# Routed experts of a layered network: TensorE's 72 tiles written out, with constant waits on the products and a tile's addresses worked out together

## The chip, the cores and the metric

The kernel runs on one NeuronCore of a Trainium2 chip. The core has five engines that run on their own and meet only through semaphores: TensorE (PE in the profile), VectorE (DVE), ScalarE (ACT), GpSimd (POOL), and SyncE (SP), which issues transfers. TensorE's work comes as pairs: a load of the stationary operand (LDWEIGHTS, engine PEld) and a product (MATMUL, engine PE). Each engine has a sequencer, which takes its instructions in order, does register arithmetic and branches itself, and hands the rest to the engine; where the profile shows a sequencer's own work, the engine's name ends in q (PEldq). The metric is the time of one execution on the device, in microseconds.

## The reference: what is computed

4096 tokens of width 256 pass through two layers, each with a residual. The change is in the routed part of the first layer:

```python
probs = softmax(x @ Wr); topk_w, topk_idx = top_k(probs, 2)     # 8 experts, 2 for each token
topk_w = topk_w / sum(topk_w)
g = x @ Wg[e]; u = x @ Wu[e]                                    # 256 -> 176, for each expert e
y = (silu(g) * u) @ Wd[e]                                       # 176 -> 256
out = sum over the token's two experts of topk_w * y
```

Only the two chosen experts of a token are computed. The other parts (two dense layers with adapters before each routed part, and the second layer's experts) are in phases of their own, which the change leaves as they are.

## The kernel before

**Three phases.** `phase_1` computes the first adapter layer and the routing, `phase_2` the routed experts of the first layer, `phase_3` gathers their results and does the second layer. Each phase is a block: all engines meet at its end.

**Phase 2.** The (token, expert) pairs are sorted by expert into `NT` = 72 tiles of 128 rows, a tile with one expert. GpSimd gathers a tile's rows by an indirect transfer into `xg` (8 places). For tile n TensorE does four things:

- `turn_x`: two transposes of 128x128 into `px` (L921). ACT then splits `px` into a rounded part `xh` and DVE the rest `xl` (L990, L1024).
- `gate_up`: 6 products of 352 columns into `pg` (L106, L107, L108 in `mm3`, which makes one product of full precision out of three). ACT and DVE make the hidden values `hid` (L995, L1028).
- `turn_hidden`: two transposes into `ph` (L941). ACT splits off `hh` (L1000), DVE the rest `hl` (L1033, semaphore `h_lo`).
- `down`: 6 products of 256 columns into `py`, the last 3 of them over 48 rows. DVE copies `py` to `yb` (L1039), SP stores it.

**Order on TensorE.** In a step n the order is `gate_up(n)`, `turn_x(n+2)`, `down(n-2)`, `turn_hidden(n-1)`. So `down` of a tile comes one step after its `turn_hidden`, with the next `gate_up` and one `turn_x` between them.

**The loop.** `over_turns` writes the first turn of 8 steps out, puts the next 7 turns into a loop of the engine (`Fori`, line 877) and writes the last one out. In the loop n depends on the loop's register, so each `wait_ge` waits for a register's value, and the sequencer works out that value first. The products' addresses depend on the tile's expert: a turn's 8 experts are packed in one number in `turn_experts`, which `value_load` (L958) reads into a register; at the start of a turn in the loop it is read twice (for the turn, and for the turn before, whose last two tiles `down` still has to do). From the number the expert is `// 8**j % 8`, and an address is worked out right ahead of the product that uses it.

**Waits.** `reach(eng, sem, value)` is a `wait_ge`; `reach_then` adds, in the loop, an increment of a counter. `phase_1` and `phase_3` have many products whose wait is a constant: there the instruction of the product carries it, as order's rows show for `p_pd<-p_hl` of phase 1 (`[waits p1_h_lo]`, L106) and for `p_pm<-p_at_col` (L490).

Of the kernel before, what the change touches and what calls it, by code (L numbers as in the profile page):

```python
# [8 lines left out]
P = 128  # L9
B, S, D = 128, 32, 256  # L10
# [5 lines left out]
KD = D // P  # L16
E = 8
# [3 lines left out]
IM = 176  # L21
IMR = IM - P
# [22 lines left out]
BLKM = KD * 2 * IM + D  # L45
# [797 lines left out]
def phase_2(nc, A, big, signals):  # L843
# [4 lines left out]
    with ExitStack() as memory:  # L848
# [41 lines left out]
        with nc.Block() as block:  # L890
# [22 lines left out]

            @block.tensor
            def _(pe):
                def turn_x(n, j):

                    pe.wait_ge(x_in[j % RX], 16 * (n // UNROLL + 1) if isinstance(n, int) else j_turn(n, j))
                    reach_then(pe, x_lo, n - 1, pe_passed)
                    for k in range(KD):  # L920
                        last = pe.transpose(px[j % 2][:, k * P:(k + 1) * P], xg[:, j % RX, k * P:(k + 1) * P], ident[:, :])  # L921
                    last.then_inc(x_turned, 1)

                def j_turn(n, j):
                    return (turn_of[0] + j // UNROLL + 1) * 16

                def gate_up(n, j, expert):
                    pe.wait_ge(x_lo, n + 1)
                    reach(pe, hu_done, n - 1)
                    for k in range(KD):  # L930
                        last = mm3(pe, pg[j % 2][:, 0:2 * IM],
                                   (xh[:, j % R4, k * P:(k + 1) * P], xl[:, j % R4, k * P:(k + 1) * P]),
                                   tuple(a[:, bass.ds(expert * BLKM + k * 2 * IM, 2 * IM)] for a in (mh, ml)),
                                   k == 0, k == KD - 1)
                    last.then_inc(gu_done, 1)

                def turn_hidden(n, j):
                    pe.wait_ge(hu_done, n + 1)
                    reach_then(pe, h_lo, n - 1, pe_passed)
                    for k in range(2):  # L940
                        last = pe.transpose(ph[j % 2][:, k * P:(k + 1) * P], hid[:, j % R4, k * P:(k + 1) * P], ident[:, :])  # L941
                    last.then_inc(h_turned, 1)

                def down(n, j, expert):
                    pe.wait_ge(h_lo, n + 1)
                    reach(pe, y_taken, n - 1)
                    out, s = py[j % 2][:, 0:D], j % R4
                    mm3(pe, out, (hh[:, s, 0:P], hl[:, s, 0:P]),
                        tuple(a[:, bass.ds(expert * BLKM + KD * 2 * IM, D)] for a in (mh, ml)), True, False)
                    mm3(pe, out, (hh[0:IMR, s, P:2 * P], hl[0:IMR, s, P:2 * P]),  # L950
                        tuple(a[:, bass.ds(expert * D, D)] for a in (dwh, dwl)), False, True).then_inc(y_done, 1)

                turn_of = [0]

                def body(i, first, last):
                    turn_of[0] = i
                    def word(turn):
                        return nc.tensor.value_load(big["turn_experts"][0:1, bass.ds(turn, 1)],  # L958
                                                    min_val=0, max_val=E ** UNROLL - 1)


                    def expert(j):
                        return words[int(j < 0)] // E ** (j % UNROLL) % E

                    words = [word(i), None]
                    for j, n in steps(i, first, last):
                        if runs(j, 0, first, last):
                            gate_up(n, j, expert(j))
                        if runs(j, -2, first, last):
                            turn_x(n + 2, j + 2)  # L970
                        if runs(j, 2, first, last):
                            if first and j == 2:
                                pe.wait_ge(down_lo, 1)
                            if not first and j == 0:
                                words[1] = word(i - 1)
                            down(n - 2, j - 2, expert(j - 2))
                        if runs(j, 1, first, last):
                            turn_hidden(n - 1, j - 1)

                turn_x(0, 0)  # L980
                turn_x(1, 1)
                pe.wait_ge(hid_zero, 1)
                over_turns(pe, body)

            @block.scalar
            def _(act):
# [1052 lines left out]
```

## Time and profile before

| what | value |
|---|---|
| runs of before | 1305.4, 1305.9, 1311.0 us; median 1305.9 |
| profiled execution: its own time, its span | 1309.1 us, 1307.3 us |
| busy: PE, PEld, DVE, ACT, POOL | 92%, 73%, 54%, 34%, 33% of the span |
| mean granted clock of TensorE | 0.961 of full speed |
| phase 2: first product of a tile, last product of `py` | 520.2 us, 718.9 us |

The span is from the first to the last instruction; the time around it in the profiled execution is 1309.1 - 1307.3 = 1.8 us. A product's record is laid over the one before, since products are pipelined: what counts for the pace is how far the starts lie apart, not the duration. An engine's idle time is counted between such records, so short delays of a start don't show as idle.

### The profile page before, as it was taken

Reading aid. Unit: us, or ns where it says so; the run is one execution under the profiler, and the core shown is the slowest. Engines: PE = TensorE matmul, PEld = TensorE weight load, DVE = VectorE, ACT = ScalarE, POOL = GpSimd, SP = SyncE. Lnnn points to the kernel's source line nnn. Section 1 sums busy time; section 2 is a strip of 40 time slices with the busy share of each in tenths; the row PEclk is TensorE's granted clock in tenths of the full one; section 3 lists DMA queues with packets and bytes.
Section 4 is the critical chain, followed back from the end, with each engine's and each line's share of the span. In section 5 each row is a group of like instructions: output and inputs, shape, how many; then the busy total and the mean of one; then the engine's idle time right before and its main releaser. Section 6 shows DMA issues by size and latency. Waiting matters only on the chain. (4 is left out here: it accounts for less than half of the span.)

```text
span 1307.3 us, 19305 instructions
## 1 busy us (share of the span) xinstructions
PE 1196.3 (92%) x5842; PEld 956.0 (73%) x5843; DVE 705.8 (54%) x1533; ACT 442.4 (34%) x871; POOL 437.6 (33%) x454
## 2 busy tenths in 40 slices
PE   6999999999999973999999158999999999999997
PEld 5787878787787862878787136787878787878776
DVE  4436353443636346555555125767676767665653
ACT  4332323223232321333333124434343535343421
POOL 0213222232313222655552313434334343332222
PEclk9999999999999995999999578999999999999999
DMA  5010000001010002443442302020202020200010
GB/s 200 1 46 30 21 29 25 25 25 37 13 45 13 26 1 64 118 125 115 123 116 81 103 16 65 17 81 17 81 17 82 14 84 19 83 25 33 1 33 17
DMA packets 52147, 67.47 MB, mean 52 GB/s; under 512 B 5819, under 2 KB 44497, under 8 KB 52049
## 3 DMA queue, kind: packets, MB, share of 16 engines
q1 hardware_dynamic: 45569, 49.00, 11.8%
q0 software_dynamic: 6528, 17.83, 4.8%
q8 instruction: 28, 0.46, 0.1%
q14 instruction: 22, 0.18, 0.0%
HBM read 44.79 MB, written 22.02 MB: 51 GB/s over the span
## 5 line engine op out<-in xcount | busy, mean ns | idle before, releaser
L825 POOL TENSOR_TENSOR p_hl<-p_s,p_hh 128x512 fp32r<-128x512 f32 x64 | 84.1, 1315 | 351.4 <-ACT p_hh L583 351.4
L674 DVE TENSOR_TENSOR p_s<-p_s,p_pair 128x512 f32<-128x512 f32 x64 | 44.0, 687 | 151.3 <-ACT p_s L578 150.2
L1831 POOL TENSOR_TENSOR p_cl<-p_s,p_ch 128x512 fp32r<-128x512 f32 (+1 forms) x48 | 69.0, 1438 | 169.0 <-ACT p_ch L1545 169.0
L578 ACT ACTIVATE p_s<-p_pair 128x512 f32<-128x512 f32 x64 | 38.3, 598 | 233.7 <-PE p_pair L108 233.7
L1691 DVE TENSOR_TENSOR p_s<-p_s,p_pair 128x512 f32<-128x512 f32 (+1 forms) x96 | 65.2, 684 | 93.6 <-ACT p_s L1540 90.4
L1831 POOL TENSOR_TENSOR p_ml<-p_mx,p_mh 128x512 fp32r<-128x512 f32 (+1 forms) x48 | 66.5, 1387 | 111.7 <-ACT p_mh L1550 111.7
L106 PE MATMUL p_pair<-w_xl,w_wh 128*128 128x512 f32 x256 | 102.5, 400 | 0.0
L107 PE MATMUL p_pair<-w_xh,w_wl 128*128 128x512 f32 x256 | 101.6, 397 | 0.0
L108 PE MATMUL p_pair<-w_xh,w_wh 128*128 128x512 f32 x256 | 101.6, 397 | 0.0
L1540 ACT ACTIVATE p_s<-p_pair 128x512 f32<-128x512 f32 (+1 forms) x96 | 57.2, 596 | 107.1 <-PE p_pair L108 106.6
L1852 POOL DMA_INDIRECT w_xraw<-y,p_places x64 | 66.1, 1033 | 79.6 <-DVE p_xc L1646 66.3
L1698 DVE TENSOR_TENSOR p_s<-p_s,p_wv 128x512 f32<-128x512 f32 x96 | 80.1, 847 | 3.9 <-ACT p_wv L1533 1.5
L106 PE MATMUL p_pair<-p_ul,w_wh 128*128 128x512 f32 x192 | 78.2, 407 | 3.4 <-DVE p_s L1691 3.4
L1092 POOL DMA_INDIRECT p_xg<-h,p_tokens x72 | 71.1, 988 | 27.5 <-POOL p_tokens L1088 12.2
L106 PE MATMUL p_pair<-p_yl,w_wh 128*128 128x512 f32 x176 | 72.0, 409 | 4.0 <-DVE p_s L1691 4.0
L107 PE MATMUL p_pair<-p_uh,w_wl 128*128 128x512 f32 x192 | 75.1, 391 | 0.0
L108 PE MATMUL p_pair<-p_uh,w_wh 128*128 128x512 f32 x192 | 74.8, 390 | 0.0
L107 PE MATMUL p_pair<-p_yh,w_wl 128*128 128x512 f32 x176 | 70.1, 398 | 0.0
L108 PE MATMUL p_pair<-p_yh,w_wh 128*128 128x512 f32 x176 | 69.8, 397 | 0.0
L106 PE MATMUL p_pg<-m_ml,w_xh 128*128 x144 | 54.0, 375 | 5.2 <-issue 3.6
L106 PE MATMUL p_pf<-w_wl,p_mh 128*128 128x256 f32 x192 | 58.1, 303 | 0.0
L108 PEld LDWEIGHTS p_pair<-w_xh,w_wh 128*128 128x128 f32 x256 | 48.3, 189 | 11.6
(322 smaller groups left out, 3234.4 us busy)
## 6 DMA issues: line engine op xcount, KB each, us to landing
y<-p_yb SPq DMA_DIRECT2D x72, 128.0 KB, 1.7
p_stage<-w SPq DMA_DIRECT2D x36, 121.5 KB, 2.4
w_xraw<-xT SPq DMA_DIRECT2D x8, 512.0 KB, 3.6
h<-p_rows SPq DMA_DIRECT2D x8, 512.0 KB, 3.2
p_xc<-x SPq DMA_DIRECT2D x8, 512.0 KB, 4.5
x<-p_xc SPq DMA_DIRECT2D x8, 512.0 KB, 3.0
p_yo<-x SPq DMA_DIRECT2D x8, 512.0 KB, 3.9
out<-p_yo SPq DMA_DIRECT2D x8, 512.0 KB, 3.0
```

Of the source, the lines that this page charges most:

```text
L106: pe.matmul(out, wh, xl, start=start, stop=False, skip_group_check=True)
L107: pe.matmul(out, wl, xh, start=False, stop=False, skip_group_check=True)
L108: return pe.matmul(out, wh, xh, start=False, stop=stop, skip_group_check=True)
L578: nc.scalar.activation(s[:, c % 2, :], pair[c % 2][0][:, :], ACT.Silu).then_inc(s_done, 1)
L674: nc.vector.tensor_tensor(s[:, c % 2, :], s[:, c % 2, :], pair[c % 2][1][:, :], ALU.mult).then_inc(h_done, 1)
L825: nc.gpsimd.tensor_tensor(hl[:, c % RING, :], s[:, c % 2, :], hh[:, c % RING, :], ALU.subtract).then_inc(h_lo, 1)
L1092: nc.gpsimd.indirect_dma_start(xg[:, j, :], None, A["h"], bass.IndirectOffsetOnAxis(ap=tokens[half][:, place:place + 1], axis=0)).then_inc ...
L1540: nc.scalar.activation(s[r(c), c % 2, i, :], up_gate(c)[0], ACT.Silu).then_inc((s0_done, s1_done)[i], 1)
L1691: V.tensor_tensor(sv, sv, up_gate(c)[1], ALU.mult).then_inc((m0_done, m1_done)[i], 1)
L1698: V.tensor_tensor(sv, sv, wv[r(c), q, i, :], ALU.mult).then_inc((c0_done, c1_done)[i], 1)
L1831: nc.gpsimd.tensor_tensor(out, a, b, ALU.subtract).then_inc(sem, 1)
L1852: nc.gpsimd.indirect_dma_start(yg[:, b, k, :], None, A["y"], bass.IndirectOffsetOnAxis(ap=places[:, at:at + 1], axis=0)).then_inc(y_in[b], 16)
```

## The change

TensorE's part of phase 2 is written out for all 72 tiles, so that every wait is for a constant. Four waits are dropped, since another wait implies them: `turn_x` for `x_lo` n-1, `gate_up` for `hu_done` n-1, `turn_hidden` for `h_lo` n-1, `down` for `y_taken` n-1 (with them go the counter's increments). `of_expert` works out all of a tile's addresses at the tile's start, ahead of `gate_up`. The number with a turn's experts is read once a turn, at a fixed address. The other engines keep their loops.

```diff
-                def turn_x(n, j):
-                    pe.wait_ge(x_in[j % RX], 16 * (n // UNROLL + 1) if isinstance(n, int) else j_turn(n, j))
-                    reach_then(pe, x_lo, n - 1, pe_passed)
+                def turn_x(n):
+                    pe.wait_ge(x_in[n % RX], 16 * (n // RX + 1))
...
-                def gate_up(n, j, expert):
+                def gate_up(n, weights):
                     pe.wait_ge(x_lo, n + 1)
-                    reach(pe, hu_done, n - 1)
...
-                                   tuple(a[:, bass.ds(expert * BLKM + k * 2 * IM, 2 * IM)] for a in (mh, ml)),
-                                   k == 0, k == KD - 1)
+                                   weights[k], k == 0, k == KD - 1)
...
-                def turn_hidden(n, j):
+                def turn_hidden(n):
                     pe.wait_ge(hu_done, n + 1)
-                    reach_then(pe, h_lo, n - 1, pe_passed)
...
-                def down(n, j, expert):
+                def down(n, weights):
                     pe.wait_ge(h_lo, n + 1)
-                    reach(pe, y_taken, n - 1)
...
+                def of_expert(e):
+                    at, rest = e * BLKM, e * D
+                    up = [tuple(a[:, bass.ds(at + k * 2 * IM, 2 * IM)] for a in (mh, ml)) for k in range(KD)]
+                    low = [tuple(a[:, bass.ds(at + KD * 2 * IM, D)] for a in (mh, ml)),
+                           tuple(a[:, bass.ds(rest, D)] for a in (dwh, dwl))]
+                    for both in up + low:
+                        for a in both:
+                            pe.lower_ap(a)
+                    return up, low
...
-                over_turns(pe, body)
+                chosen = {}
+                for n in range(NT + 2):
+                    if n < NT:
+                        if n % UNROLL == 0:
+                            experts = word(n // UNROLL)
+                        chosen[n] = of_expert(experts // E ** (n % UNROLL) % E)
+                        gate_up(n, chosen[n][0])
+                    if n + 2 < NT:
+                        turn_x(n + 2)
+                    if n >= 2:
+                        if n == 2:
+                            pe.wait_ge(down_lo, 1)
+                        down(n - 2, chosen[n - 2][1])
+                    if 1 <= n <= NT:
+                        turn_hidden(n - 1)
```

**Place one: TensorE where a turn begins.** Before, from the loop's head to the first product of `gate_up` (ISA and REGISTER_ALU are the sequencer's register work, p2_ stands for phase 2's semaphores):

```order
L877 ISA
L958 TENSOR_LOAD w_turn_experts
L958 ISA x2
L928 ISA
L93 REGISTER_ALU [waits p2_x_lo]
L106 ISA [waits p2_hu_done]
L106 MATMUL p_pg<-m_ml,w_xh 128x352
```

Now, from the last products of the turn before to the same product:

```order
L934 MATMUL p_ph<-w_ident_f,p_hid 128x128 [waits p2_hu_done]
L934 MATMUL p_ph<-w_ident_f,p_hid 128x128
L944 TENSOR_LOAD w_turn_experts
L944 ISA x2
L954 ISA x3
L106 MATMUL p_pg<-m_ml,w_xh 128x352 [waits p2_x_lo]
```

The branch and the loop's register are gone, and the wait stands on the product itself. The three address instructions of the tile stand behind the read. The second read of a turn, ahead of `down`, is gone too.

**Place two: TensorE in a tile in the middle of a turn, from `turn_x` through `down`.** Before:

```order
L921 MATMUL p_px<-w_ident_f,p_xg 128x128 [waits p2_x_in3,p2_x_lo]
L921 MATMUL p_px<-w_ident_f,p_xg 128x128
L106 ISA [waits p2_y_taken,p2_h_lo]
L106 MATMUL p_py<-m_ml,p_hh 128x256
L107 REGISTER_ALU
L107 MATMUL p_py<-m_mh,p_hl 128x256
L108 MATMUL p_py<-m_mh,p_hh 128x256
L106 ISA
L106 MATMUL p_py<-p_dwl,p_hh 128x256
L107 REGISTER_ALU
```

Now:

```order
L920 MATMUL p_px<-w_ident_f,p_xg 128x128 [waits p2_x_in3]
L920 MATMUL p_px<-w_ident_f,p_xg 128x128
L106 MATMUL p_py<-m_ml,p_hh 128x256 [waits p2_h_lo]
L107 MATMUL p_py<-m_mh,p_hl 128x256
L108 MATMUL p_py<-m_mh,p_hh 128x256
L106 MATMUL p_py<-p_dwl,p_hh 128x256
L107 MATMUL p_py<-p_dwh,p_hl 128x256
L108 MATMUL p_py<-p_dwh,p_hh 128x256
L934 MATMUL p_ph<-w_ident_f,p_hid 128x128 [waits p2_hu_done]
```

The wait for `h_lo` moved from a register instruction of the sequencer to the first product of `py`, and no register work stands between the products.

## Rows read from the trace of the kernel before

**Rows 1.** Busy time of one turn: window, width, engines' busy us, clock, DMA share, GB/s

```profile
562.90:584.59 21.69, 20.89 (x129) 17.66 (x129) 12.35 (x33) 7.71 (x24) 12.39 (x19) 1.00 0.40 120
```

**Rows 2.** Waits of PE over the whole span: us in total, times, longest

```profile
PE p_pg L106 <- issue: 3.6, 8, 0.5
PE p_py L106 <- issue: 2.3, 7, 0.4
```

**Rows 3.** Timeline of one step: start us, us, engine, line, operation, names, idle before

```profile
568.40 0.44 PE L941 MATMUL p_ph<-w_ident_f,p_hid 128*128 128x128 f32 x2
568.88 0.37 ACT L1000 CAST p_hh<-p_ph 128x256 fp32r<-128x256 f32 x1 [1.05 <-PE p_ph L941]
569.29 0.42 DVE L1033 TENSOR_TENSOR p_hl<-p_ph,p_hh 128x256 fp32r<-128x256 f32 x1 [0.35 <-ACT p_hh L1000]
...
569.65 0.38 PE L921 MATMUL p_px<-w_ident_f,p_xg 128*128 128x128 f32 x2
569.85 0.19 PEld L106 LDWEIGHTS p_py<-m_ml,p_hh 128*128 128x128 f32 x1
...
570.94 0.44 PE L941 MATMUL p_ph<-w_ident_f,p_hid 128*128 128x128 f32 x2
```

**Rows 4.** Timeline of the last tiles, where neither gate_up nor turn_x is left

```profile
713.40 0.44 PE L941 MATMUL p_ph<-w_ident_f,p_hid 128*128 128x128 f32 x2
...
714.28 0.42 DVE L1033 TENSOR_TENSOR p_hl<-p_ph,p_hh 128x256 fp32r<-128x256 f32 x1 [0.35 <-ACT p_hh L1000]
714.84 0.19 PEld L106 LDWEIGHTS p_py<-m_ml,p_hh 128*128 128x128 f32 x1 [1.24 <-issue]
```

**Rows 5.** Timeline of phase 1: a load whose product carries the wait

```profile
505.07 0.41 DVE L714 TENSOR_SCALAR p_at_col<-p_cb,p_col,p_number 128x256 fp32r<-128x256 bf16 x1
505.53 0.29 PEld L490 LDWEIGHTS p_pm<-p_at_col,p_at_row 128*128 128x128 f32 x1 [0.23 <-DVE p_at_col L714]
```

**Rows 6.** Tile px: one transpose's product alone (min/median/max ns)

```profile
L921 PE MATMUL p_px<-w_ident_f,p_xg x144: 270/272/477, 517.0 to 707.2; 128*128 128x128 f32 x144
```

**Rows 7.** Timeline of a turn's start: py's load ahead, then the two late loads

```profile
582.53 0.19 PEld L106 LDWEIGHTS p_py<-m_ml,p_hh 128*128 128x128 f32 x1
...
584.58 0.19 PEld L106 LDWEIGHTS p_pg<-m_ml,w_xh 128*128 128x128 f32 x1 [0.74 <-issue]
...
586.33 0.19 PEld L106 LDWEIGHTS p_py<-m_ml,p_hh 128*128 128x128 f32 x1 [0.54 <-issue]
```

**Rows 8.** TensorE's sequencer at that turn's start, by line: ns min/median/max, first to last start

```profile
L877 PEldq COMPARE_BRANCH  x1: 218/218/218, 583.2 to 583.2; - x1
L877 PEldq FUSED_REGOPS  x1: 50/50/50, 583.5 to 583.5; - x1
L958 PEldq TENSOR_LOAD <-w_turn_experts x1: 297/297/297, 583.6 to 583.6; - x1
L958 PEldq FUSED_REGOPS  x1: 157/157/157, 583.9 to 583.9; - x1
L106 PEldq FUSED_REGOPS  x1: 117/117/117, 584.4 to 584.4; - x1
```

**Rows 9.** Phase 2's begin: a load that waits for a gather, and the sequencer's next instruction

```profile
517.89 0.29 PEld L921 LDWEIGHTS p_px<-w_ident_f,p_xg 128*128 128x128 f32 x2 [0.61 <-DMA p_xg<-h,p_tokens]
...
L958 PEldq TENSOR_LOAD <-w_turn_experts x1: 495/495/495, 517.9 to 517.9; - x1
```

**Rows 10.** Tile py: its first product, all 72 tiles (ns, first and last start)

```profile
L106 PE MATMUL p_py<-m_ml,p_hh x72: 366/380/574, 526.5 to 717.4; 128*128 x72
```

**Rows 11.** Timeline of phase 1, PE: the second product carries a wait that is met

```profile
445.39 0.40 PE L108 MATMUL p_pair<-p_xah,w_wh 128*128 128x512 f32 x1
445.63 0.39 PE L106 MATMUL p_pd<-p_hl,w_wh 128*128 128x512 f32 x1
```

**Rows 12.** DMA queues in 900 to 1000 us: TensorE's instructions in phase 3

```profile
q8 instruction: 3, 0.05, 0.2%
```

**Rows 13.** Sequencer instructions of L106, L107 in the loop, 541.1 to 692.9 us

```profile
L106 PEldq FUSED_REGOPS  x224: 46/46/178, 541.3 to 692.8; - x112
```

More of the change, by code:

```diff
@@ L915, in _ @@
             def _(pe):
-                def turn_x(n, j):
-                    pe.wait_ge(x_in[j % RX], 16 * (n // UNROLL + 1) if isinstance(n, int) else j_turn(n, j))
-                    reach_then(pe, x_lo, n - 1, pe_passed)
+                def turn_x(n):
+                    pe.wait_ge(x_in[n % RX], 16 * (n // RX + 1))
                     for k in range(KD):
-                        last = pe.transpose(px[j % 2][:, k * P:(k + 1) * P], xg[:, j % RX, k * P:(k + 1) * P], ident[:, :])
+                        last = pe.transpose(px[n % 2][:, k * P:(k + 1) * P], xg[:, n % RX, k * P:(k + 1) * P], ident[:, :])
@@ L922, in turn_x @@
                     last.then_inc(x_turned, 1)
-                def j_turn(n, j):
-                    return (turn_of[0] + j // UNROLL + 1) * 16
-                def gate_up(n, j, expert):
+                def gate_up(n, weights):
                     pe.wait_ge(x_lo, n + 1)
-                    reach(pe, hu_done, n - 1)
                     for k in range(KD):
-                        last = mm3(pe, pg[j % 2][:, 0:2 * IM],
-                                   (xh[:, j % R4, k * P:(k + 1) * P], xl[:, j % R4, k * P:(k + 1) * P]),
-                                   tuple(a[:, bass.ds(expert * BLKM + k * 2 * IM, 2 * IM)] for a in (mh, ml)),
-                                   k == 0, k == KD - 1)
+                        last = mm3(pe, pg[n % 2][:, 0:2 * IM],
+                                   (xh[:, n % R4, k * P:(k + 1) * P], xl[:, n % R4, k * P:(k + 1) * P]),
+                                   weights[k], k == 0, k == KD - 1)
@@ L935, in gate_up @@
                     last.then_inc(gu_done, 1)
-                def turn_hidden(n, j):
+                def turn_hidden(n):
                     pe.wait_ge(hu_done, n + 1)
-                    reach_then(pe, h_lo, n - 1, pe_passed)
                     for k in range(2):
-                        last = pe.transpose(ph[j % 2][:, k * P:(k + 1) * P], hid[:, j % R4, k * P:(k + 1) * P], ident[:, :])
+                        last = pe.transpose(ph[n % 2][:, k * P:(k + 1) * P], hid[:, n % R4, k * P:(k + 1) * P], ident[:, :])
@@ L942, in turn_hidden @@
                     last.then_inc(h_turned, 1)
-                def down(n, j, expert):
+                def down(n, weights):
                     pe.wait_ge(h_lo, n + 1)
-                    reach(pe, y_taken, n - 1)
[L947 to L978, printed above, removed]
@@ L980, in _, with word @@
-                turn_x(0, 0)
-                turn_x(1, 1)
-                pe.wait_ge(hid_zero, 1)
-                over_turns(pe, body)
+                    out, s = py[n % 2][:, 0:D], n % R4
+                    mm3(pe, out, (hh[:, s, 0:P], hl[:, s, 0:P]), weights[0], True, False)
+                    mm3(pe, out, (hh[0:IMR, s, P:2 * P], hl[0:IMR, s, P:2 * P]), weights[1], False, True).then_inc(y_done, 1)
+                def word(turn):
+                    return nc.tensor.value_load(big["turn_experts"][0:1, turn:turn + 1], min_val=0, max_val=E ** UNROLL - 1)
@@ new lines, in _ @@
+                turn_x(0)
+                turn_x(1)
+                pe.wait_ge(hid_zero, 1)
+                chosen = {}
[13 more added lines that the diff above has]
+                        turn_hidden(n - 1)
```

## The prediction

> **What bounds the kernel now.** I read the stage first, then one step of it, then a turn's start. Phase 2's steps fill the stretch from the first product of `py` at 526.5 us to the last tile's at 717.4, which is 190.9 us for 71 steps, 2.69 each [rows 10]. One turn of 8 steps takes 21.69 us at full clock, with PE busy 20.89 of it, PEld 17.66, DVE 12.35, ACT 7.71 and GpSimd 12.39 [rows 1]. So TensorE looks full, and the page's waits give it only 3.6 + 2.3 = 5.9 us of idle time that nothing released, over the whole program [rows 2]. But its records overlap, so a start that comes late hides in them. The starts tell more.
>
> In the middle of a turn a step takes 570.94 - 568.40 = 2.54 us [rows 3]. Follow it: the transposes of `ph` start at 568.40; ACT starts `hh` at 568.88; DVE makes `hl` from 569.29 to 569.71; the first load of `py` starts at 569.85; the next `ph` at 570.94. The five parts are 0.48, 0.41, 0.42, 0.14 and 1.09, and their sum is the step. This ring closes on itself. Is the ring the bound, or does TensorE only happen to be there at the time? The last tiles decide: there neither `gate_up` nor `turn_x` is left, TensorE has nothing to do after `ph`, and yet from `ph` to `py`'s load it is 714.84 - 713.40 = 1.44 us, as 569.85 - 568.40 = 1.45 in a full step, with the same 0.14 behind `hl`'s end at 714.70 [rows 3, 4]. **The ring sets the step.**
>
> TensorE's own work is just inside it. The transposes of `px` start at 569.65 and their two records end 0.38 later, while one takes 0.27 [rows 3, 6]; so the second starts 0.11 after the first, at 569.76, and a load that is ready starts with the product ahead of it. `py`'s load could start at 569.76 instead of 569.85: 0.09 us of slack. By its own work TensorE's step is 2.54 - 0.09 = 2.45.
>
> Eight steps of 2.54 are 20.32, but the turn takes 21.69: 1.37 more. It lies at the turn's start, where the load of `gate_up` comes at 584.58 after 0.74 us of idle and that of `py` at 586.33 after 0.54 [rows 7]. There the sequencer is the bound: from the branch at 583.2 it goes through branch (0.22), loop register (0.05), read of the experts (0.30), its unpacking (0.16), waits' values and the addresses (0.12) [rows 8]. Those shown add up to 0.84 of the 1.38 to the load; three short ones not shown and a gap of some 0.055 at each instruction are the rest. The second read ahead of `down` does the same again. Over all 71 steps: 190.9 - 71 x 2.54 = 10.6 us, for 8 turn starts 1.3 each.
>
> **The change, part by part.**
>
> *Wait on the product.* Before, `h_lo` is waited for by a register instruction of the sequencer, whose work (0.046 us in most cases, up to 0.178 [rows 13]) and hand-over come after the release: 0.14 us from `hl`'s end to the load [rows 3, 4]. Now the product carries it. What that takes is shown in phase 1: DVE's `p_at_col` ends at 505.48, the load that waits for it starts at 505.53, 0.05 us [rows 5]. So the ring loses 0.14 - 0.05 = 0.09 and by rounding of the rows perhaps 0.08: I take 0.08, a ring of 2.46. TensorE's own 2.45 is then as good as equal. The bounds are 0 (the product's wait is no quicker with a register address) and 0.09 (TensorE's own work). For 71 steps: 71 x 0.08 = 5.7 us, bounds 0 and 6.4. Behind this product on TensorE's queue are the rest of `py` and the next `ph`, for which ACT waits in the ring; they all move up with it.
>
> *Turn starts.* The branch, the loop register, the waits' register values and the second read go. One read stays, with the unpacking, and three address instructions of up to 6 operations. Does it still hold up `gate_up`? I count from the release of `h_lo`, at which the sequencer stands (next part). Before: release at 582.53 - 0.14 = 582.39, branch at 583.2, load at 584.58: 2.19 us [rows 7, 8]. Ahead of the branch stood six instructions of register work and waits between the products of `py` and `ph`, at about 0.1 each with their gaps, 0.6 of the 0.8; they go, and 0.2 is left for handing on 16 loads and products. Then the read with its unpacking and check, 0.30 + 0.16 + 0.02 + 3 gaps = 0.64; then three address instructions, the first like the costliest seen (0.18), two at 0.06, and 3 gaps: 0.46. With the wait's own 0.05 that is 1.35 us. TensorE wants the load 0.05 + 1.09 + 0.17 = 1.31 after the release (0.17 is the pair of transposes of `ph`). So 0.04 late, and as these are small differences I take 0.1 for a turn. The bounds are 0 and 0.5 (each address instruction at 0.18, and the read at the 0.50 of the first one [rows 9]). 8 turn starts now cost 8 x 0.1 = 0.8 us in place of 10.6: 9.8 us saved, bounds 6.6 and 10.6.
>
> *Address work in the middle of a turn.* 3 instructions with gaps, 0.46 us, after 0.2 for handing on: `gate_up` is ready 0.7 after the release and wanted at 1.31. Costed at nothing; its cover is the 1.09 us of `py`. It would show from 0.6 us more.
>
> *The dropped waits.* All four are met long before in each step of the rows, and cost the sequencer 0.1 each at places where it stands still afterwards at `h_lo` anyway. Nothing beside what is counted above.
>
> *How far ahead does the sequencer get?* When a load stands at its wait, the sequencer stands too: the load of `px` that waits for its gather starts at 517.89, and the sequencer's next instruction behind it, the read of the experts, at 517.9, although it had nothing else to wait for [rows 9]. So the read of a turn can't start before `h_lo` is released, and the 0.1 above stays. The Trainium skill (TensorE: Matmul & The Clock Gate, Architectural detail: the array is 16x 32x32, not 1x 128x128) gives TensorE a queue of 64 instructions. If loads that still wait could be put into it, two steps would fit, and a turn start would cost nothing: by that rule the sum would be 16.3 us. By the row it is 15.5.
>
> *The other engines* keep their loops. POOL has 12.39 of 21.69 us in use and the gathers run 8 tiles ahead; in a turn of 8 x 2.46 + 0.1 = 19.8 us it has room. DVE and ACT go round their own loop after `hl` and before the next `gate_up` ends.
>
> **Sum.** 5.7 + 9.8 = 15.5 us. The profiled execution took 1309.1 us and would take 1293.6; it lies 3.2 over the median of the runs, 1305.9, so the median becomes 1290.4.
>
> **The rivals.**
>
> *Only the turn starts gain* (12 in 100). The wait on a product with a register address is released no sooner, or another link of the ring grows by as much. For it speaks that no row shows such a product with its own wait; against, that the load's wait in phase 1 is of the same kind and 0.05. 1305.9 - 9.8 = 1296.1.
>
> *The turn starts stay half open* (10 in 100): the address work and the read are slow, 0.5 a turn. 1305.9 - 5.7 - 6.6 = 1293.6.
>
> *The turn starts vanish wholly and the step is 2.45* (8 in 100): the sequencer gets past a load that waits, so that the read and the addresses are done under the products ahead. Against it stands the read at 517.9 that began with the waiting load [rows 9]. 6.4 + 10.6 = 17: 1288.9. This is what the Trainium skill's queue of 64 (the section named above) would give.
>
> *Instruction fetch shows* (5 in 100). The code written out is read once, not looped. In phase 3's straight code the queue brings 3 packets in 100 us, 0.05 MB, and TensorE has no idle time there that nothing released [rows 2, 12]. At that pace phase 2 needs some 5 to 10 packets. If each stood open for a microsecond, as an estimate from 0.2% of 16 engines' 100 us for three of them (1.1 us each): 1290.4 + 10 = 1300. The Trainium skill (Runtime: NRT & Kernel Launch, Instruction fetch mechanics) calls this cost mostly hidden, and says a taken branch out of the window is what costs.
>
> *Slower: a load with a wait of its own can't go ahead under the product before it* (3 in 100). Four loads of a step carry one now (`px`, `pg`, `py`, `ph`). If each started only after the product before, it would be late by some 0.1: 4 x 72 x 0.1 = 28.8, 1290.4 + 28.8 = 1319. It turns the sign from 15.5 / 288 = 0.054 us each. Against it: in phase 1 the product of `p_pd` carries a wait that is met, and starts 0.24 us after the one ahead, the pace of its neighbours [rows 11].
>
> The forecast itself has 62 in 100. Its own range is 1288.5 to 1293. The 80% range goes from the case of everything gained, with a microsecond for the scatter of the runs, to the case of turn starts alone with the same: 1287 to 1297.5. Faster or slower counts from 0.5%, 6.5 us, which is what a measurement of this kernel can tell. All cases but the last two gain more than that, 92 in 100; the fetch case lies at the border and the three runs shown scatter over 5.6 us, so 0.89 faster, 0.07 the same, 0.04 slower.
>
> **What would show it.** A step of 2.45 to 2.47 in the middle of a turn; 0.05 from the end of `hl` to `py`'s load, in the last tiles too; no idle time ahead of `py` at a turn's start and at most 0.2 ahead of `gate_up`; 71 steps in about 175.4 us; phase 3 as before. The prediction is wrong if the ring's 0.14 stays, if a load's start no longer falls on the start of the product ahead of it, or if idle time without a releaser appears within a turn.

## The result

The changed kernel takes 1292.8 us (median of 4 runs, 1292.0 to 1293.9), the kernel before 1308.4 on the same occasion (4 runs, 1305.4 to 1312.3): a ratio of 0.9883, 95% interval 0.9862 to 0.9903, so 1.2% faster. Forecast were 1290.4 in a range of 1287 to 1297.5. The two profiled executions lie 1309.1 - 1293.5 = 15.6 us apart, where the sum was 15.5. The time came out 2.4 us over the forecast because the kernel before itself ran about as much longer here (1308.4) than in its three runs ahead of the prediction (1305.9).

The page of the changed kernel (span 1291.6 us) gives the busy times and TensorE's instruction queue:

```profile
PE 1187.7 (92%) x5842; PEld 954.5 (74%) x5842; DVE 705.4 (55%) x1533; ACT 442.4 (34%) x871; POOL 436.7 (34%) x454
...
q8 instruction: 34, 0.56, 0.2%
```

PE's share is still 92%, as before: the share doesn't tell that 15 us went. What does is the tile `py` (ns min/median/max, first and last start):

```profile
L106 PE MATMUL p_py<-m_ml,p_hh x72: 364/367/580, 527.1 to 703.0; 128*128 x72
```

From 527.1 to 703.0 it is 175.9 us for the 71 steps, where [rows 10] has 190.9; forecast were 175.4. So 15.0 of the 15.6 us come from phase 2's steps; of the spans (1307.3 and 1291.6), the part ahead of the first `py` is 0.6 us longer now and that behind the last is 1.3 shorter. One turn, the stretch that answers to [rows 1], by window (width, busy us of PE, PEld, DVE, ACT, POOL, granted clock, DMA share, GB/s):

```profile
562.90:582.68 19.78, 19.78 (x129) 17.43 (x129) 12.35 (x32) 7.70 (x24) 12.43 (x18) 1.00 0.45 133
```

The counts of products and the busy times of DVE, ACT and GpSimd are those of [rows 1] within 0.04 us; the turn is 19.78 instead of 21.69. The timeline in the middle of a turn, against [rows 3]:

```profile
567.74 0.44 PE L934 MATMUL p_ph<-w_ident_f,p_hid 128*128 128x128 f32 x2
...
568.21 0.37 ACT L991 CAST p_hh<-p_ph 128x256 fp32r<-128x256 f32 x1 [0.90 <-PE p_ph L934]
...
568.62 0.42 DVE L1024 TENSOR_TENSOR p_hl<-p_ph,p_hh 128x256 fp32r<-128x256 f32 x1 [0.26 <-ACT p_hh L991]
568.98 0.38 PE L920 MATMUL p_px<-w_ident_f,p_xg 128*128 128x128 f32 x2
569.10 0.19 PEld L106 LDWEIGHTS p_py<-m_ml,p_hh 128*128 128x128 f32 x1
...
569.43 0.28 PE L108 MATMUL p_py<-m_mh,p_hh 128*128 x1
569.64 0.18 PEld L106 LDWEIGHTS p_py<-p_dwl,p_hh 48*128 48x128 f32 x1
569.64 0.38 PE L106 MATMUL p_py<-p_dwl,p_hh 48*128 x1
...
569.87 0.28 PE L107 MATMUL p_py<-p_dwh,p_hl 48*128 x1
...
569.99 0.27 PE L108 MATMUL p_py<-p_dwh,p_hh 48*128 x1
570.19 0.44 PE L934 MATMUL p_ph<-w_ident_f,p_hid 128*128 128x128 f32 x2
```

The ring is 0.47 (`ph` to `hh`), 0.41 (to `hl`), 0.42 (`hl`), 0.06 (to `py`'s load) and 1.09 (to the next `ph`): 570.19 - 567.74 = 2.45. Over all steps in the middle of a turn it is 2.45 to 2.48, 2.46 for most. The other four links are those of before within 0.01; only the one from `hl`'s end to `py`'s load went from 0.14 to 0.06. In the last tiles, where nothing else is on TensorE, it is 0.05 (against [rows 4]; 697.05 + 0.42 = 697.47 is `hl`'s end):

```profile
697.05 0.42 DVE L1024 TENSOR_TENSOR p_hl<-p_ph,p_hh 128x256 fp32r<-128x256 f32 x1 [0.35 <-ACT p_hh L991]
697.52 0.19 PEld L106 LDWEIGHTS p_py<-m_ml,p_hh 128*128 128x128 f32 x1 [0.24 <-DVE p_hl L1024]
```

A turn's start, against [rows 7]: the load of `py`, and that of the next `gate_up`, by the timeline:

```profile
578.96 0.19 PEld L106 LDWEIGHTS p_py<-m_ml,p_hh 128*128 128x128 f32 x1
...
580.23 0.19 PEld L106 LDWEIGHTS p_pg<-m_ml,w_xh 128*128 128x128 f32 x1
```

And between them TensorE's sequencer, by line, against [rows 8]: the read of the experts (its unpacking follows at 579.3, 0.15 us) and the three instructions with the addresses.

```profile
L944 PEldq TENSOR_LOAD <-w_turn_experts x1: 299/299/299, 579.0 to 579.0; - x1
...
L954 PEldq FUSED_REGOPS  x3: 69/80/131, 579.6 to 579.9; - x3
```

The read starts with the load that waited, as in [rows 9], and the addresses are done by about 580.0, before `gate_up`'s load at 580.23, which has no idle time ahead of it. In the waits of 526 to 704 us nothing is left of `gate_up`'s idle time of [rows 2], and of idle time without a releaser for `py` and `ph` only this:

```profile
PEld p_py L106 <- issue: 0.2, 1, 0.2
PEld p_ph L934 <- issue: 0.2, 1, 0.2
```

Yet two steps behind a turn's start take 2.51 and 2.49 us. The timeline shows where, in the ring of such a step and of the step before it:

```profile
580.06 0.44 PE L934 MATMUL p_ph<-w_ident_f,p_hid 128*128 128x128 f32 x2
...
580.53 0.37 ACT L991 CAST p_hh<-p_ph 128x256 fp32r<-128x256 f32 x1 [0.90 <-PE p_ph L934]
...
582.52 0.44 PE L934 MATMUL p_ph<-w_ident_f,p_hid 128*128 128x128 f32 x2
...
583.06 0.37 ACT L991 CAST p_hh<-p_ph 128x256 fp32r<-128x256 f32 x1 [0.90 <-PE p_ph L934]
```

ACT's `hh` comes 0.54 us after `ph` at the second place and 0.47 at the first. ACT still runs its loop.

The last of the 71 steps takes 3.01 us, from 699.98 to 702.99, though the link from `hl` to `py`'s load is 0.06 in it too. `gate_up` and `turn_x` have ended there, TensorE stands idle for 0.92 us ahead of 699.98, and its granted clock, 1.00 (2.4 GHz) up to 700, is 0.82 from 700 to 701 and 0.50 (1.2 GHz) from 701 on. That costs 3.01 - 2.46 = 0.55 us. The kernel before hadn't this in its 71 steps (its last takes 2.53).

### The profile page after: what moved, and what is told of

Same layout as the page of the kernel before. It is cut to its first block and busy times, and to the rows that moved or that the text cites. A ratio compares the mean times of both kernels' runs of the same rounds, so it can differ in the third digit from the quotient of the medians.

```text
span 1291.6 us, 18534 instructions
## 1 busy us (share of the span) xinstructions
PE 1187.7 (92%) x5842; PEld 954.5 (74%) x5842; DVE 705.4 (55%) x1533; ACT 442.4 (34%) x871; POOL 436.7 (34%) x454
## 5 line engine op out<-in xcount | busy, mean ns | idle before, releaser
L106 PE MATMUL p_pair<-w_xl,w_wh 128*128 128x512 f32 x256 | 102.2, 399 | 0.0
L107 PE MATMUL p_pair<-w_xh,w_wl 128*128 128x512 f32 x256 | 101.2, 395 | 0.0
L106 PE MATMUL p_pair<-p_ul,w_wh 128*128 128x512 f32 x192 | 78.2, 407 | 3.4 <-DVE p_s L1682 3.4
L106 PE MATMUL p_pair<-p_yl,w_wh 128*128 128x512 f32 x176 | 71.8, 408 | 4.0 <-DVE p_s L1682 4.0
L107 PE MATMUL p_pair<-p_uh,w_wl 128*128 128x512 f32 x192 | 75.1, 391 | 0.0
L107 PE MATMUL p_pair<-p_yh,w_wl 128*128 128x512 f32 x176 | 70.4, 400 | 0.0
L106 PE MATMUL p_pf<-w_wl,p_mh 128*128 128x256 f32 x192 | 58.1, 303 | 0.0
L107 PEld LDWEIGHTS p_pair<-w_xh,w_wl 128*128 128x128 f32 x256 | 48.2, 188 | 10.5
```

## The experiments

A latency is from `hl`'s end to the start of the load of `py`. A "step of the read" is the one at a turn's start in which TensorE's sequencer reads the experts. The ratios are all to the kernel before on the same chip; beside them stands that of the changed kernel, 0.9883. "71 steps" is read from the tile `py` as above.

**1. The addresses back in place**. Of the changed kernel:

```diff
-                        chosen[n] = of_expert(experts // E ** (n % UNROLL) % E)
-                        gate_up(n, chosen[n][0])
+                        chosen[n] = experts // E ** (n % UNROLL) % E
+                        gate_up(n, chosen[n])
```

> The changed kernel with one part undone: the addresses are worked out where each product is issued, as before the change, so that the wait for h_lo falls on a register instruction again; everything else (72 tiles written out, constants, four waits dropped) stays. My theory (what the step costs is where h_lo's wait stands): from hl's end to py's load it is 0.13 to 0.14 us again, a step of 2.54 in the middle of a turn, 71 x 0.08 = 5.7 us more than the changed kernel, 1298.5, and the turn starts stay nearly closed (0.1 to 0.3 each), so up to 1300. First rival (the step got shorter because waits and registers' values are fewer, not by where the addresses stand): the same time as the changed kernel within 1 us, 1292.8, and a latency of 0.05 to 0.07. Second rival (the one place for addresses matters at turn starts instead): a step of 2.46 but 0.5 us or more at each turn start, 1296 or more.

Measured: 1299.0 us, ratio 0.9915 (0.9901 to 0.9928). The timeline of a step, then the tile `py`:

```profile
569.47 0.43 DVE L1027 TENSOR_TENSOR p_hl<-p_ph,p_hh 128x256 fp32r<-128x256 f32 x1 [0.26 <-ACT p_hh L994]
...
570.03 0.19 PEld L106 LDWEIGHTS p_py<-m_ml,p_hh 128*128 128x128 f32 x1
```

```profile
L106 PE MATMUL p_py<-m_ml,p_hh x72: 365/380/578, 526.6 to 708.9; 128*128 x72
```

The latency is 0.13 again, the step 2.54, the 71 steps 182.3 us: 6.4 more than the changed kernel. Of the 182.3 - 71 x 2.54 = 2.0 us above the plain steps, half lies at the turn starts, some 0.13 each, and half in the last tiles, where the last step takes 3.14 us at a lower granted clock (0.50 from 706 us on). My theory holds. It also parts the gain: 8.6 of the 15.0 us come with constants and no loop, 6.4 with the place of the address work. How much of the 8.6 belongs to the branch, to the second read and to the waits' register values wasn't tried apart.

**2. The loop kept, the addresses ahead**. Of the kernel before:

```diff
-                            gate_up(n, j, expert(j))
+                            chosen[j] = of_expert(expert(j), True, last or j < UNROLL - 2)
+                            gate_up(n, j, chosen[j][0])
...
-                            down(n - 2, j - 2, expert(j - 2))
+                            down(n - 2, j - 2, chosen[j - 2][1])
```

> The kernel before the change with one part done: the addresses are worked out ahead of the products, so that the product of py carries the wait for h_lo, now against a register's value; the loop, its branch, the two reads of the experts and all the waits stay. My theory: 0.05 to 0.07 us from hl's end to py's load, a step of 2.46, turn starts still 1.3 each: 5.7 us less than before, 1302.7 beside 1308.4. The rival of my prediction by which a product that waits against a register is released no sooner: 0.14 stays, 1308. Third way (the address work ahead of the products makes the turn starts longer, because all of it lies between the read and the load): steps of 2.46 but 1.6 or more at a turn start, 1305 or more.

Measured: 1304.8, ratio 0.9961 (0.9948 to 0.9975). The same two views:

```profile
569.32 0.43 DVE L1044 TENSOR_TENSOR p_hl<-p_ph,p_hh 128x256 fp32r<-128x256 f32 x1 [0.35 <-ACT p_hh L1011]
569.81 0.19 PEld L106 LDWEIGHTS p_py<-m_ml,p_hh 128*128 128x128 f32 x1
```

```profile
L106 PE MATMUL p_py<-m_ml,p_hh x72: 358/368/580, 527.6 to 713.9; 128*128 x72
```

0.06 us and a step of 2.46, though the wait is against a register: the rival "only the turn starts gain" falls by this too. The turn starts are (186.3 - 71 x 2.46) / 8 = 1.45 each in place of 1.3, between my two cases. That the same sequencer work has less to hide under is my reading; no run shows it apart.

**3. `h_lo`'s wait on an instruction of its own, with a constant**. Of the changed kernel, in `down`:

```diff
+                    reach(pe, y_taken, n - 1)
                     pe.wait_ge(h_lo, n + 1)
```

> The changed kernel with one of the four dropped waits put back, that for y_taken, written ahead of that for h_lo: the product then carries y_taken, which is long met, and h_lo's wait stands on an instruction of its own on the sequencer just ahead of it. My theory (where h_lo's wait stands sets the ring): the release now passes through one more instruction of the sequencer, so from hl's end to py's load it is 0.10 to 0.14 us, a step of 2.50 to 2.54 and 3 to 5.7 us more than the changed kernel: 1296 to 1298.5. The rival (it is the register's work that costs, a constant wait costs nothing wherever it stands): 0.05 to 0.07, a step of 2.46, the time of the changed kernel within 1 us.

Measured: 1297.0, ratio 0.9899 (0.9884 to 0.9914); its interval and the changed kernel's overlap, so the trace decides, by the same two views:

```profile
569.34 0.42 DVE L1025 TENSOR_TENSOR p_hl<-p_ph,p_hh 128x256 fp32r<-128x256 f32 x1 [0.26 <-ACT p_hh L992]
569.88 0.19 PEld L106 LDWEIGHTS p_py<-m_ml,p_hh 128*128 128x128 f32 x1
```

```profile
L106 PE MATMUL p_py<-m_ml,p_hh x72: 355/358/367, 526.9 to 706.6; 128*128 x72
```

0.12 us, a step of 2.52 to 2.53, and 179.7 us, 3.8 more than the changed kernel (4.3 without the last step, which has the full clock here and takes 2.52), with one added wait that is always met. The sequencer now has an instruction for `h_lo` alone, of 0.051 us:

```profile
L939 PEldq EVENT_SEMAPHORE  x4: 51/51/51, 567.3 to 574.9; - x4
```

The rival (constants cost nothing wherever they stand) falls. Of the 0.08 us that the ring gained, some 0.06 is the instruction that stood between the release and the product, and 0.02 that it did a register's work (the rows are rounded to 0.01).

**4. All four dropped waits back, each behind the one that stays**. In the four functions:

```diff
+                    reach(pe, x_lo, n - 1)
...
+                    reach(pe, hu_done, n - 1)
...
+                    reach(pe, h_lo, n - 1)
...
+                    reach(pe, y_taken, n - 1)
```

> The changed kernel with all four dropped waits put back, against constants, each behind the wait that stays, so that the product of py still carries h_lo. My theory (they are met long before, and cost the sequencer some 0.1 us each where it is ahead anyway): from hl's end to py's load 0.05 to 0.07, a step of 2.46 to 2.47, the time of the changed kernel within 1 us, 1293 to 1295. Rival (each wait costs the path its 0.1 in every step): 0.1 a step for each of the two in the ring, 2.56 or more, 1301 or more. In between: the wait for y_taken stands between the release and the product, 0.03 to 0.06 more, 1297.

Measured: 1293.8, ratio 0.9878 (0.9862 to 0.9895), as the changed kernel. The step is 2.46 and the latency 0.05 to 0.07. But the 71 steps take 177.4 us, 1.5 more: some 2.1 more at the turn starts (2.53 to 3.07 for the step of the read, 2.51 in the changed kernel), and 0.6 less in the last step, which takes 2.45 here. The sequencer's read of the experts, by line, first here and then in the changed kernel:

```profile
L948 PEldq TENSOR_LOAD <-w_turn_experts x7: 338/489/739, 560.0 to 680.4; - x7
```

```profile
L944 PEldq TENSOR_LOAD <-w_turn_experts x7: 297/300/309, 559.2 to 677.8; - x7
```

It takes 0.49 us instead of 0.30 (in experiment 1 too: 0.49), and starts one instruction later. Why a read that starts 0.12 later takes longer stays open.

**5. `ph` ahead of `py`, in the loop of before**. No wait is touched:

```diff
+                        if runs(j, 1, first, last):
+                            turn_hidden(n - 1, j - 1)
                         if runs(j, 2, first, last):
...
-                        if runs(j, 1, first, last):
-                            turn_hidden(n - 1, j - 1)
```

> The kernel before the change, its waits and its loop untouched, with the transposes of ph put ahead of the products of py on TensorE: ACT's hh and DVE's hl then have the products of py to run under, and no ring closes through py. My theory (ring of 2.54, TensorE's own step of 2.45, turn starts of 1.3 by the sequencer): a step of 2.45 to 2.47 in the middle of a turn, turn starts as before, 5 to 6.4 us less than before: 1302 to 1303.5 beside 1308.4. The rival (TensorE's own work or its sequencer sets the 2.54, and the ring happens to be as long): 1308, a step of 2.54. Another rival: ph's wait for hid comes late instead (hid is made after pg by two engines), a step over 2.54 and slower than before.

Measured: 1303.3, ratio 0.9948 (0.9934 to 0.9961). One step by the timeline:

```profile
569.39 0.36 PE L106 MATMUL p_py<-m_ml,p_hh 128*128 x1
...
571.01 0.41 DVE L1033 TENSOR_TENSOR p_hl<-p_ph,p_hh 128x256 fp32r<-128x256 f32 x1
...
571.90 0.37 PE L106 MATMUL p_py<-m_ml,p_hh 128*128 x1
```

`hl` is now ready at 571.42, 0.48 ahead of the product that takes it: the ring is open, and the step falls, with every wait as slow as before. So the ring did set the 2.54. But the step is 2.50 to 2.51, not 2.45: TensorE's own work is 0.05 longer in this order, and that was no part of my count.

**6. The 48 rows widened to 128**. Of the changed kernel; the added rows are zeros, on both sides, and the weights in memory get 80 rows of zeros too (not shown):

```diff
-        draw = m.sb("draw", [IMR, E * D])
-        dwh, dwl = m.sb("dwh", [IMR, E * D], F32R), m.sb("dwl", [IMR, E * D], F32R)
+        draw = m.sb("draw", [P, E * D])
+        dwh, dwl = m.sb("dwh", [P, E * D], F32R), m.sb("dwl", [P, E * D], F32R)
...
-                    mm3(pe, out, (hh[0:IMR, s, P:2 * P], hl[0:IMR, s, P:2 * P]), weights[1], False, True).then_inc(y_done, 1)
+                    mm3(pe, out, (hh[:, s, P:2 * P], hl[:, s, P:2 * P]), weights[1], False, True).then_inc(y_done, 1)
```

> The changed kernel with the second half of the down product widened from 48 rows to 128: the 80 added rows of the weights are zeros, and those of hh and hl are the zero columns of hid turned, so nothing is left out. No product then changes the number of rows. In the trace of the changed kernel the first product of 48 rows starts 0.21 us after the one ahead, and the first of 128 rows behind it 0.20, where their neighbours take 0.12 and 0.11: 0.18 us a step that lies both in the ring (from py to ph) and in TensorE's own work. If a change of the row count costs this: the step goes from 2.46 to 2.28, 71 x 0.18 = 12.8 us less, of which the turn starts take back up to 0.2 each (the read and the addresses have 0.18 less to hide under), so 1281 to 1283 beside 1294. Rival (the gap belongs to the change of the weights' tensor or to reading another part of the array, not to the rows): no change, 1294. Second rival: DVE or ACT becomes the ring (DVE has some 1.6 us of work a step, ACT 1.1): a step of 2.4 at best, 1288 or more.

Measured: 1269.9, ratio 0.9699 (0.9686 to 0.9713): 24 us less than the changed kernel, twice what I expected. The timeline:

```profile
568.55 0.28 PE L108 MATMUL p_py<-m_mh,p_hh 128*128 x1
568.56 0.19 PEld L106 LDWEIGHTS p_py<-p_dwl,p_hh 128*128 128x128 f32 x1
568.67 0.28 PE L106 MATMUL p_py<-p_dwl,p_hh 128*128 x1
```

With 128 rows the load of `p_dwl` starts at 568.56, with the product ahead of it, and its own product at 568.67, 0.12 after that. With 48 rows (the step of the changed kernel above) load and product both start at 569.64, 0.21 after the product ahead, and the next product another 0.23 later, where its neighbour follows by 0.12. At a change of the row count the load doesn't go ahead under the product before; from 128 to 48 rows that costs 0.09 + 0.11 in two intervals together, and back to 128 rows, at `ph`, 0.08 + 0.05 (0.20 and 0.19 between starts here, 0.12 and 0.14 with 128 rows). I had read only the first interval of each. The sum is 0.33, and the step went from 2.46 to 2.13. The rival falls: the products still change from `m_mh` to `p_dwl`, and the gap is gone.

**7. The same widening in the kernel before**.

> The kernel before the change with nothing but the down product's second half widened to 128 rows (zeros). By the ring: py to ph is 0.18 us shorter, the step 2.54 - 0.18 = 2.36, since from hl's end to py's load it stays 0.14; the turn starts (sequencer) stay or grow by up to 0.2, as there is less work to hide them under: 71 x 0.18 = 12.8 less, up to 1.6 given back: 1297 to 1299 beside 1309.6. If the sequencer rather than the ring sets the step in the middle of a turn: no change there.

Measured: 1287.2, ratio 0.9827 (0.9810 to 0.9844), the step 2.20 where I expected 2.36, for the same reason as in experiment 6. This padding with zeros alone gives more than the whole change. From 2.20 to 2.13 (experiment 6) the ring's latency (0.14 to 0.06) is again what differs.

**8. Widened rows and `ph` ahead of `py`**, experiment 6 with `turn_hidden(n - 1)` moved ahead of `down(n - 2)`.

> e5_padded_rows with the transposes of ph put ahead of the products of py on TensorE, so that hh and hl are made under py and the ring is open. If the ring still sets the step of e5_padded_rows: up to some 0.1 less a step, 7 us. If TensorE's own work sets it (it was 2.45 to 2.46 beside a ring of 2.46, and both lose the same 0.18): no gain, and the order costs the 0.04 that it cost in e4_loop_hidden_ahead (2.50 there beside 2.46), 3 us more than e5_padded_rows.

Measured: 1267.5, ratio 0.9674 (0.9659 to 0.9689), the lowest ratio here (experiment 9 is its equal), 3.3% below the kernel before and 2 to 3 us below experiment 6 (the intervals overlap). The step is 2.11. One turn by window:

```profile
572.10:589.20 17.10, 17.10 (x129) 16.77 (x129) 11.62 (x33) 6.92 (x24) 12.67 (x19) 1.00 0.52 153
```

PEld is at 98% of the turn: with the ring open TensorE itself is the bound. The order's price of 0.05 (experiment 5) doesn't show without the changes of the row count.

**9. The read half a turn earlier**, in experiment 8's kernel:

```diff
+                        if n == 0:
+                            ahead = word(0)
...
-                            experts = word(n // UNROLL)
+                            experts = ahead
+                        if n % UNROLL == UNROLL // 2 and n + UNROLL < NT + UNROLL // 2:
+                            ahead = word(n // UNROLL + 1)
```

> e6_padded_hidden_ahead (all 128 rows, ph ahead of py) with one thing more: the expert word of a turn is read half a turn before its first tile wants it, instead of directly ahead of gate_up. In e6_padded_hidden_ahead a turn's start costs 0.23 to 0.25 us more than its neighbours (2.34 to 2.36 beside 2.11). If that is the read with its unpacking on TensorE's sequencer (0.30 + 0.15 and gaps, which no longer fit under the shorter py): the turn starts close to 2.11 to 2.15, 8 x 0.2 = 1.7 us less, 1265.7 beside 1267.5; the unpacking still stands there. If it is the loop of ACT and DVE at the turn's start: no change, 2.34 stays.

Measured: 1267.4, ratio 0.9676 (0.9658 to 0.9693): nothing. The long step only moved with the read, to the middle of the turn. The first products of `py`:

```profile
580.03 0.36 PE L106 MATMUL p_py<-m_ml,p_hh 128*128 x1
...
582.40 0.36 PE L106 MATMUL p_py<-m_ml,p_hh 128*128 x1
```

2.37 us between them, where the other steps take 2.11. The cause was rightly named in the main (the long step goes with the read) and the remedy wrong: the sequencer has no lead in the middle of a turn either, so the read costs its 0.25 us there too. In experiment 10 the long step takes 2.27 to 2.29 with the read in the same place, so some 0.09 of the 0.26 goes with the loops of ACT and DVE; how, no run shows.

**10. ACT and DVE written out as well, in experiment 9's kernel**.

```diff
-                over_turns(act, body)
+                for i in range(TURNS):
+                    body(i, i == 0, i == TURNS - 1)
...
-                over_turns(dve, body)
+                for i in range(TURNS):
+                    body(i, i == 0, i == TURNS - 1)
```

> e8_read_early with the loops of ACT and DVE written out with constant waits too, as TensorE's is. If what is left at a turn's start is their branches and register work: every step 2.11, up to 1 us less, 1265 to 1266. If the written-out code of more engines costs instruction fetches: idle time without a releaser, and slower.

Measured: 1273.9, ratio 0.9736 (0.9718 to 0.9753): 6 to 8 us slower than without it. The 71 steps are 0.6 us shorter; the loss is in phase 3, where DVE stands still for 3.4 us at one place (next run).

**11. The two edits of experiment 10 on the changed kernel**.

> The changed kernel with the loops of ACT and DVE written out with constant waits. In the trace of the changed kernel the two steps behind a turn's start take 2.51 and 2.49 instead of 2.46, and in them ACT begins hh 0.55 us after ph's load instead of 0.48, its wait then standing on a register instruction. If that is the cause: 2.46 in these steps too, 8 x 0.08 = 0.6 us less in the 71 steps (175.3 beside 175.9), which the time hardly shows. If the cause is TensorE's read of the experts: they stay at 2.51 and 2.49.

Measured: 1298.1, ratio 0.9922 (0.9906 to 0.9938), 4 to 5 us slower than the changed kernel, though the 71 steps take 175.0 and all of them 2.43 to 2.48. The loss is in phase 3, at the taken branch of DVE's loop there (line 1189 in this kernel, 1187 in the changed one). DVE's sequencer by line, then DVE's next operation by the timeline, then the instruction queue in 949 to 955 us:

```profile
L1189 DVEq COMPARE_BRANCH  x1: 80/80/80, 950.6 to 950.6; - x1
L1189 DVEq FUSED_REGOPS  x1: 81/81/81, 953.5 to 953.5; - x1
```

```profile
953.59 0.69 DVE L1684 TENSOR_TENSOR p_s<-p_s,p_pair 64x512 f32<-64x512 f32 x1 [3.25 <-issue]
```

```profile
q14 instruction: 2, 0.02, 0.9%
```

And the same place in the changed kernel:

```profile
L1187 DVEq COMPARE_BRANCH  x1: 63/63/63, 951.5 to 951.5; - x1
L1187 DVEq FUSED_REGOPS  x1: 80/80/80, 951.9 to 951.9; - x1
```

From the branch to the next instruction it is 2.9 us instead of 0.4, while two packets of instructions arrive. The changed kernel has none on this queue between 949.5 and 955.5 us. The Trainium skill (Runtime: NRT & Kernel Launch, Instruction fetch mechanics) says that a taken branch whose target isn't held on the chip has to fetch it first. The two packets in that stretch agree with it; that the target was not held is not shown.

The 2.5 us more are only part of the loss. TensorE waits for this DVE operation (idle for 2.34 us ahead of 954.33), and then its granted clock falls: 0.87 in 952 to 956 us and 0.71 in 956 to 960, where the changed kernel has 1.00 throughout. Starts of neighbouring products lie 0.42 apart instead of 0.23 until about 958:

```profile
952.00:956.00 4.00, 1.67 (x5) 1.39 (x6) 1.19 (x5) 0.00 (x0) 0.00 (x0) 0.87 0.01 2
956.00:960.00 4.00, 4.00 (x15) 2.08 (x15) 3.79 (x7) 1.97 (x4) 1.28 (x1) 0.71 0.00 2
```

From DVE's transpose ahead of this branch (`p_vt`, 950.0) to its next one it is 69.1 us, in the changed kernel 64.6: the 4.5 more are the loss.

**12. ACT alone written out**, the ACT half of the edit above.

> The changed kernel with ACT's loop alone written out with constant waits; DVE keeps its loop. In e10_act_dve_written_out phase 2 lost the 0.85 us that was expected, yet the kernel came out some 4 us slower than the changed one: in phase 3 DVE's taken branch at 950.5 us is followed by 2.8 us without an instruction, where the changed kernel has 0.3. If this comes from DVE's own longer code (its loop lies elsewhere in it, and the start of the loop has to be fetched again): with DVE's loop kept the branch takes 0.3 again, and the time is that of the changed kernel, 1294. If any engine's longer code does it: 1297 to 1298 again. For phase 2: if ACT's register waits are what the steps behind a turn's start have too much, they take 2.46 here; if it is DVE's, 2.49 to 2.51 stay.

Measured: 1293.2, ratio 0.9875 (0.9858 to 0.9891), the time of the changed kernel. DVE's branch in phase 3 takes 0.34 us to the next instruction again: it is DVE's own longer code that costs there. The tile `py`, then the ring at the turn's start by the timeline:

```profile
L106 PE MATMUL p_py<-m_ml,p_hh x72: 364/368/582, 526.8 to 701.7; 128*128 x72
```

```profile
582.07 0.44 PE L934 MATMUL p_ph<-w_ident_f,p_hid 128*128 128x128 f32 x2
...
582.55 0.37 ACT L991 CAST p_hh<-p_ph 128x256 fp32r<-128x256 f32 x1 [0.90 <-PE p_ph L934]
```

0.48 us from `ph` to `hh`, no step over 2.48, and 174.9 us for the 71 steps, with TensorE's read of the experts as it was. So the two long steps of the changed kernel are ACT's. They make up some 0.5 of the 1.0 us between 175.9 and 174.9; the rest is the last step, 2.46 here and 3.01 there.

## Why the prediction was right, step by step

*The ring sets the step*: shown. It shrinks with its one link (experiments 1, 2, 3) and opens when `ph` moves ahead (5).

*The wait on the product, 0.14 to 0.05*: shown, 0.05 to 0.07 in the middle of a turn, with a constant or with a register. The step of 2.46 is as forecast. The mechanism was put as the register instruction's work; experiment 3 shows that most of it is having any instruction between the release and the product.

*TensorE's own work, 2.45*: it was right for this order, as `py`'s load now starts within 0.01 us of where TensorE lets it (569.10 against the second transpose at about 569.09). It was taken from the rows as one lump; two changes of the row count in it, 0.33 us together in the step, lie in the timeline of the kernel before as well, and are a part of the price of both its ring and TensorE's own work.

*Turn starts, 1.3 to 0.1*: the number was right; a turn of 19.78 is 0.10 over 8 x 2.46. Over all, 175.9 - 71 x 2.46 = 1.2 us, of which some 0.7 are the turn starts and 0.55 the last step at its lower clock:

```profile
700.00:704.00 4.00, 3.08 (x12) 2.10 (x12) 0.85 (x2) 0.37 (x1) 0.00 (x0) 0.58 0.19 66
```

Its reason was wrong, and that 0.1 came out is luck. I costed the sequencer at 1.35 us against 1.31 that TensorE leaves it. The term that failed is the 0.2 for handing on 16 loads and products ahead of the read: the read starts at 579.0, with the load. The sequencer is some 0.2 us early, and `gate_up` isn't late at all. The 0.1 that is left goes with ACT's loop (experiment 12): there ACT starts `hh` 0.07 later once a turn. That it is a case of the very cost that I had removed from TensorE, a wait on a register instruction, is likely; which instruction of ACT's loop it is wasn't tried.

*Address work in the middle of a turn at nothing*: right; it ends under `py`.

*The dropped waits at nothing*: right for the time, 0.9878 beside 0.9883; in the trace they are worth 1.5 us at the turn starts (experiment 4), less than a measurement of the kernel tells.

*How far ahead the sequencer gets*: the read of every turn begins with the waiting load, as in [rows 9], and not before. But between the two stand 16 loads and products in program order, which then took no time that can be seen. Whether they had been handed on already and only the read was held back, the trace doesn't tell.

*Instruction fetch*: the queue brought 10 packets in phase 2 where I expected 5 to 10, and there is 0.4 us of idle time without a releaser. On TensorE the written-out code cost nothing that shows. That it is not so by rule, experiments 10 and 11 show on DVE.

*The sum*: 9.8 + 5.7 = 15.5. By the rows the steps gave 9.9 + 5.7, less 0.55 for the clock in the last one, which the sum didn't have: 15.0. That the time came out at 15.6 is in part luck: the first `py` starts at 526.5 to 527.7 us in the kernels with 48 rows, and phase 3 with the end takes 588.1 to 590.1 us in those of them that keep DVE's loop.

## What to carry to other kernels

Look for the ring before the busy share: starts of one instruction of each engine in a step, their differences, and the tiles at the end where the other work is gone. A wait that ends last belongs on the product itself: keep register work and other waits for the same place ahead of it, or imply them. Then look at the bound that you arrive at (here TensorE's own pace) for gaps between products: here, padding 48 rows with zeros gave more than the whole rewriting. Writing a loop out is to be paid for on each engine apart, and the bill can come in another phase, at a branch that has nothing to do with it.

## What the runs showed of the hardware that I had not expected

- A change of the number of rows between products keeps the load from starting under the product ahead: 0.21 and 0.23 us between starts where 0.12 is usual (128 to 48 rows), 0.20 and 0.19 in place of 0.12 and 0.14 (48 to 128); 0.33 us a step in all.
- A wait with a constant on an instruction of its own just ahead of a product costs 0.12 us from release to load; on the product it is 0.05 to 0.07; on a register instruction 0.13 to 0.14.
- A product whose wait is against a register's value is released as soon as one with a constant: 0.06 us.
- The read of a number into a sequencer's register takes 0.30 us or about 0.49, depending on what stands ahead of it (experiments 1 and 4). Not explained.
- 2.9 us from a taken branch to the next instruction on DVE, after its own code had become longer by a written-out loop; 0.4 otherwise. TensorE, idle for 2.34 us by it, then had a granted clock of 0.87 and 0.71 in the next two stretches of 4 us.
- In the last tiles, with TensorE idle for 0.92 us in each of the last two steps, its granted clock fell from 1.00 to 0.50 within 700 to 701 us, and the last step took 3.01 us instead of 2.46.
